# Part of a gathered weighted sum moved from TensorE to ScalarE and VectorE, and TensorE's order of work changed, in a two-layer graph kernel

### What does this kernel compute?

```python
h = jnp.maximum(_layernorm(x), 0.0)                  # x: 4096 x 256
# layer 0
node_att = softmax(h @ node_w, axis=0)
q = h @ edge_w
e = jnp.where(adj > 0, q @ q.T, NEG_BIG)
edge_att = softmax(e, axis=1)
x = x + (adj * (node_att * edge_att)) @ (h @ weight) + bias
# layer 1
h = jnp.maximum(_layernorm(x), 0.0)
A_ = adj + eye;  d = rsqrt(A_.sum(axis=1))
x = x + relu(((A_ * d[:, None] * d[None, :]) @ h) @ W)
```

### Which lines change?

- Of the six places of `z`, the first three are summed outside TensorE into a tile `SUM` (128 x 256): ScalarE multiplies the first gathered tile by its weight, VectorE adds the second and then the third with one operation each. TensorE adds the transpose of `SUM` to the remaining three products in the same bank. ScalarE makes the diagonals of places 3 and 4, VectorE only the edge matrix.
- TensorE's order within a pass is now: lists, turns, `z`, `g_edges`, `to_weights`, prefixes, the product with W0, the late products of the first stage, `by_row`, and then the codes of tile `i+4`. Up to pass 8 the codes of tile `i+3` stand where they did, between the lists and (now) `z`.
- The edge weights' result (`WT`) lies in the bank of `g_rows` and no longer in that of `by_row`'s result. The waits that guard these banks move with it.
- Four semaphores are merged into others.

```diff
+SUMMED = 3
+AHEAD0 = 8
-        WT, BR = bW[:, 0:LO], bW[:, 64:64 + LO]
+        WT, BR = bG[:, D:D + LO], bW[:, 64:64 + LO]
...
             def edge_score(t):
                 gexp.wait(v, t)
+                if t >= 1:
+                    wt_ps.wait(v, t - 1)
...
-            def diagonal(t, k):
-                if k == ADIAG:
-                    expd.wait(v, t)
-                    if t >= 2:
-                        zt_ps.wait(v, t - 2)
-                diag.by(V.tensor_scalar(DG[:, t % 2, k, :], ident[:], EX[:, t % 2, k:k + 1], None, ALU.mult))
+            def add_second(t):
+                sum_a.wait(v, t)
+                sum_b.by(V.scalar_tensor_tensor(SUM[:, t % 2, :], HJ[:, t % SLOTS, 1, :], EX[:, t % 2, 1:2], SUM[:, t % 2, :], ALU.mult, ALU.add))
+
+            def add_third(t):
+                sum_b.wait(v, t)
+                diag.by(V.scalar_tensor_tensor(SUM[:, t % 2, :], HJ[:, t % SLOTS, 2, :], EX[:, t % 2, 2:3], SUM[:, t % 2, :], ALU.mult, ALU.add))
...
@@ VectorE's loop
-                for k in range(ADIAG, KD):
-                    if c:
-                        diagonal(i - 3, k)
+                if c:
+                    add_second(i - 3)
...
                     rest(i + LEAD)
+                if c:
+                    add_third(i - 3)
...
+            def first_weighted(t):
+                expd.wait(a, t)
+                if t >= 2:
+                    zt_ps.wait(a, t - 2)
+                sum_a.by(S_.activation(SUM[:, t % 2, :], HJ[:, t % SLOTS, 0, :], ACT.Relu, scale=EX[:, t % 2, 0:1]))
...
@@ ScalarE's loop
                     exponent(i - 3)
-                    for k in range(ADIAG):
+                    first_weighted(i - 3)
+                    for k in range(SUMMED, KD):
                         diagonal(i - 3, k)
...
             def g_edges(t):
+                if t >= 2:
+                    wedge.wait(pe, t - 2)
...
             def by_row(t):
                     smask.wait(pe, t - 1)
-                    wedge.wait(pe, t - 1)
...
             def weighted(t):
                 for d in range(KC):
-                    for c in range(CH):
-                        mm = MM(bZ[:, d * P:(d + 1) * P], HJ[:, t % SLOTS, c, d * P:(d + 1) * P], DG[:, t % 2, c, :], start=c == 0, stop=c == CH - 1)
+                    MM(bZ[:, d * P:(d + 1) * P], SUM[:, t % 2, d * P:(d + 1) * P], ident[:], start=True, stop=False, is_transpose=True)
+                    for c in range(SUMMED, CH):
+                        mm = MM(bZ[:, d * P:(d + 1) * P], HJ[:, t % SLOTS, c, d * P:(d + 1) * P], DG[:, t % 2, c - SUMMED, :], start=False, stop=c == CH - 1)
...
@@ TensorE's loop
-                if i + LEAD < T:
+                if i <= AHEAD0 and i + LEAD < T:
                     codes(i + LEAD)
+                if 0 <= i - 4 < T:
+                    weighted(i - 4)
...
-                if 0 <= i - 3 < T and i < T:
+                if 0 <= i - 3 < T:
                     to_weights(i - 3)
...
-                if 0 <= i - 4 < T:
-                    weighted(i - 4)
-                if 0 <= i - 3 < T and i >= T:
-                    to_weights(i - 3)
                 if 0 <= i - 2 < T:
                     by_row(i - 2)
+                if i >= AHEAD0 and i + LEAD + 1 < T:
+                    codes(i + LEAD + 1)
```

More of the change, by code:

```diff
@@ L66 @@
 ABUF = 3
-ADIAG = 3
+SUMMED = 3
+AHEAD0 = 8
 OFTEN = 3
@@ L188, in edge_path @@
         WE = sb("WE", [P, 2])
-        DG = sb("DG", [P, 2, CH, P])
+        DG = sb("DG", [P, 2, CH - SUMMED, P])
+        SUM = sb("SUM", [P, 2, D])
         ZT = sb("ZT", [P, 2, KC, P])
@@ L245, in edge_path @@
         in_a = [sem(f"adj_in{i}") for i in range(ABUF)]
-        c_pool, c_dve, c_low, c_hj = sem("pool_constants"), sem("dve_constants"), sem("window_starts"), sem("ring_zeroed")
-        c_pow = sem("powers_made")
+        c_pool, c_dve, c_hj = sem("pool_constants"), sem("dve_constants"), sem("ring_zeroed")
         zero_in = sem("zero_rows_stored")
@@ L264, in edge_path @@
         inv, rscale = sig("row_inverse"), sig("row_scale")
-        wt_ps, wedge, diag, diag_a = sig("weights_at_edges"), sig("edge_weight"), sig("diagonals", CH - ADIAG), sig("diagonals_of_act", ADIAG)
+        wt_ps, wedge, diag, diag_a = sig("weights_at_edges"), sig("edge_weight"), sig("sums_and_edge_matrix", 2), sig("diagonals", KD - SUMMED)
+        sum_a, sum_b = sig("first_weighted"), sig("second_added")
         zt_ps, zt_sb, o_ps, x1, stat1, aggr1 = (sig(n) for n in ("z_product", "z_kept", "o_product", "x1", "stats1", "means1"))
@@ L269, in edge_path @@
         p_dve = Signal(sem("stream_placed"), 19)
-        p_ps = sem("stream_prefix")
+        p_ps = sem("stream_prefix_then_flag")
         lst2 = sig("chunk_list_steps", 4)
@@ L278, in edge_path @@
         gsoon = sem("soon_gathered")
-        end_d, end_p = sem("flag_dve"), sem("flag_turned")
+        end_d = sem("flag_dve")
         ysum, yd, turned1, y_ps, y_sb, o1_ps, o1_sb, o_add = (sig(n) for n in ("direct_summed", "y_summed", "y_turned", "y_product", "y_kept", "o1_product", "o1_kept", "o1_added"))
@@ L394, in _ @@
                 ins = V.memset(low2[:, t:t + 1], float(LOW2[t] * P))
-            ins.then_inc(c_low, 1)
+            ins.then_inc(c_dve, 1)
             V.memset(SR[:, :, L:], NOWHERE).then_inc(c_dve, 1)
@@ L563, in weighted_matrix @@
                 wedge.wait(v, t)
-                diag.by(V.tensor_scalar(DG[:, t % 2, KD, :], RT[:, t % RING, :], WE[:, t % 2:t % 2 + 1], None, ALU.mult))
+                if t >= 2:
+                    zt_ps.wait(v, t - 2)
+                diag.by(V.tensor_scalar(DG[:, t % 2, KD - SUMMED, :], RT[:, t % RING, :], WE[:, t % 2:t % 2 + 1], None, ALU.mult))
             def inverse(t):
@@ L622, in _ @@
                         ins = V.tensor_scalar(POW[:, k, :], ident[:], float(BLK << k), None, ALU.mult)
-                    ins.then_inc(c_pow, 1)
+                    ins.then_inc(edge_prod, 1)
             roots0(NGRP - 1)
@@ L719, in stream_b @@
                 step(15)
-                v.wait_ge(c_low, 1)
+                v.wait_ge(c_dve, 4)
                 p_dve.by(V.tensor_tensor(BASE2, RS2, low2[:], ALU.subtract))
@@ L778, in flag_all @@
             def flag_all():
-                v.wait_ge(end_p, 1)
+                v.wait_ge(p_ps, 2)
                 V.reduce_max(zs[0:1, 7:8], FROW, AX.X).then_inc(end_d, 1)
@@ L941, in exponent @@
                 expd.by(S_.activation(EX[:, t % 2, :], SR[:, t % 2, :], ACT.Exp, bias=MS[:, t % 2:t % 2 + 1], scale=-1.0, accum_out=es[:, t % 4:t % 4 + 1]))
-            def diagonal(t, k):
[L944 to L948, removed]
+            def first_weighted(t):
[3 more added lines that the diff above has]
+                sum_a.by(S_.activation(SUM[:, t % 2, :], HJ[:, t % SLOTS, 0, :], ACT.Relu, scale=EX[:, t % 2, 0:1]))
+            def diagonal(t, k):
+                diag_a.by(S_.activation(DG[:, t % 2, k - SUMMED, :], ident[:], ACT.Relu, scale=EX[:, t % 2, k:k + 1]))
             def keep_z(t):
@@ L1052, in _ @@
             MM = nc.tensor.matmul
-            pe.wait_ge(c_dve, 7)
+            pe.wait_ge(c_dve, 8)
             pe.wait_ge(in_e, 16)
@@ L1063, in _ @@
             mm.then_inc(edge_prod, 1)
-            pe.wait_ge(edge_prod, 4)
+            pe.wait_ge(edge_prod, 5)
             pe.wait_ge(in_n, 32)
-            pe.wait_ge(c_pow, 1)
             def turn0(t):
@@ L1222, in _ @@
                     pe.wait_ge(end_d, 7)
-                    MM(FROW, zs[:, 6:7], ident[:], start=True, stop=True).then_inc(end_p, 1)
+                    MM(FROW, zs[:, 6:7], ident[:], start=True, stop=True).then_inc(p_ps, 1)
             def gathered_sum(t):
```

### Where does the old version spend its time?

One profiled execution on the slowest core, in us unless ns is written; L12 is line 12 of the kernel. 1 busy time (PEld: TensorE's weight loads), 2 busy tenths in 40 slices (PEclk: granted clock), 3 DMA queues, 4 the chain that ended last, 5 costly groups with the idle time before them and its releaser, 6 DMA issues.

```text
span 630.7 us, 9640 instructions
## 1 busy us (share of the span) xinstructions
PE 441.5 (70%) x2520; PEld 351.5 (56%) x2520; DVE 421.8 (67%) x2199; ACT 296.2 (47%) x563; POOL 337.2 (53%) x340
## 2 busy tenths in 40 slices
PE   3465877888888888788897667622746697484576
PEld 2244655776776767667776666611435575263454
DVE  6885565898777877679776669424446586465464
ACT  6872656475675676667668344213012232212122
POOL 1033537466665655656565540753755577576751
PEclk9577786899999979999987789765858889585879
DMA  8996866688787776877864112223323334343332
GB/s 257 406 404 268 321 260 231 196 304 299 260 296 276 262 279 218 304 255 285 300 218 146 51 47 93 80 76 121 104 84 100 94 113 124 89 117 91 116 100 80
DMA packets 38652, 121.82 MB, mean 193 GB/s; under 512 B 7328, under 2 KB 25283, under 8 KB 34500
## 3 DMA queue, kind: packets, MB, share of 16 engines
q1 hardware_dynamic: 18644, 80.75, 34.8%
q0 software_dynamic: 15792, 36.23, 19.0%
q10 hardware_dynamic: 4160, 4.19, 2.0%
HBM read 115.47 MB, written 12.58 MB: 203 GB/s over the span
## 4 chain that ended last, share of the span: by engine, by line
DVE 29%; another core or an unknown queue 19%; PE 19%; issue 16%; ACT 14%; DMA 2%; DVEq 0%; ACTq 0%; SPq 0%
ACT junk L912 6%; PE lists L1232 3%; PE g_rows L1232 3%; DVE prod L525 3%; PE z L1151 2%; PE by_row L1248 2%; ACT G L960 2%; PE by_row L1083 2%; DVE st L408 1%; ACT DG L948 1%; ACT G L973 1%; PE o L1248 1%; PE code L1093 1%; DVE A L734 1%
## 5 line engine op out<-in xcount | busy, mean ns | idle before, releaser
L349 POOL DMA_INDIRECT HJ<-h_rows,NBR x192 | 194.8, 1014 | 179.8 <-DVE NBR L479 57.4
L912 ACT ACTIVATE junk<-A 128x2048 bf16<-128x2048 f32 x64 | 121.8, 1903 | 1.0
L384 POOL DMA_INDIRECT HJ<-h_rows,A x73 | 76.0, 1041 | 49.4 <-DVE A L751 28.5
L1151 PEld LDWEIGHTS z<-DG,HJ 128*128 128x128 f32 x768 | 97.7, 204 | 2.6
L1151 PE MATMUL z<-DG,HJ 128*128 128x128 f32 x768 | 96.8, 286 | 0.0
L1093 PE MATMUL code<-A,POW 128*128 128x256 bf16 x512 | 73.7, 296 | 3.4 <-issue 2.7
L525 DVE CUSTOM_DVE_ANT_0 prod<-G,HJ 128x256 f32<-128x256 f32 x160 | 64.0, 418 | 0.3 <-issue 0.3
L954 ACT COPY ZT<-z 128x256 f32<-128x256 f32 x32 | 11.9, 372 | 108.9 <-remote 89.2
L1093 PEld LDWEIGHTS code<-A,POW 128*128 128x128 bf16 x512 | 49.5, 103 | 20.6 <-issue 6.4
L1111 PE MATMUL code<-A 128*128 128x43 f16 x128 | 9.3, 194 | 57.7 <-DVE A L734 48.8
L1161 PE MATMUL o<-W,ZT 128*128 128x256 f32 x128 | 42.0, 458 | 10.3 <-ACT ZT L954 10.3
(11 more groups left out here) (199 smaller groups left out, 949.7 us busy)
## 6 DMA issues: line engine op xcount, KB each, us to landing
A<-in_adj_dram SPq DMA_DIRECT2D x32, 2048.0 KB
X<-in_x_dram SPq DMA_DIRECT2D x4, 1024.0 KB, 11.5
h_rows<-G SPq DMA_DIRECT2D x4, 1024.0 KB, 8.8
out_dram<-junk SPq DMA_DIRECT2D x32, 128.0 KB
HJ<-h_rows,NBR POOLq DMA_INDIRECT x224
h_rows<-G ACTq DMA_DIRECT2D x2, 1408.0 KB
HJ<-h_rows,A POOLq DMA_INDIRECT x73
h_rows<-G ACTq DMA_DIRECT2D x1, 1024.0 KB, 4.5
```

Source lines behind the costliest of these rows:

```text
L349: g.indirect_dma_start(out=HJ[:, t % SLOTS, c, :], out_offset=None, in_=table0, in_offset=bass.IndirectOffsetOnAxis(ap=NBR[:, t, c:c + 1], ...
L384: g.indirect_dma_start(out=HJF[:, DRING * (K2 - 1) + c % CRING, :], out_offset=None, in_=table1, in_offset=bass.IndirectOffsetOnAxis(ap=NB ...
L912: checked.by(S_.activation(junk[:], A[:, t % ABUF, j * (N // 2):(j + 1) * (N // 2)], ACT.Square, accum_out=SQ[:, t, j:j + 1]))
L1151: mm = MM(bZ[:, d * P:(d + 1) * P], HJ[:, t % SLOTS, c, d * P:(d + 1) * P], DG[:, t % 2, c, :], start=c == 0, stop=c == CH - 1)
```

### What were the times without the change?

| | us |
|---|---|
| median of 3 runs | 640.01 (638.9 to 641.57) |
| profiled execution: its own time | 632.46 |
| profiled execution: span | 630.7 |
| TensorE matmuls (PE) busy | 441.5 (70%) |
| TensorE weight loads (PEld) busy | 351.5 (56%) |
| VectorE (DVE) busy | 421.8 (67%) |
| ScalarE (ACT) busy | 296.2 (47%) |
| GpSimd (POOL) busy | 337.2 (53%) |

### What was expected?

The prediction took a ring of TensorE work ahead of VectorE's masking to bound each pass. Gains of 13 us in steady, 2 us in first and 6 us in draining passes made 21 of 640 us: 619 us, range 606 to 636 us.

### What happened to the run time?

The edit cost 9.6% of the run time.

| | before | after |
|---|---|---|
| median of 10 runs each, us | 636.97 (629.0 to 641.57) | 696.57 (690.57 to 700.79) |
| ratio after to before | | 1.096 [1.090, 1.102] |
| profiled execution: its own time, span | 632.46, 630.7 | 702.23, 700.4 |
| exponent of tile 6 to exponent of tile 28, us | 220.2 (10.01 a pass) | 272.2 (12.37 a pass) |
| exponent of the last tile, us from the start | 395.9 | 468.0 |

The change makes the kernel slower by about 60 us. All of the loss lies before the last exponent: 72.1 us, of which 17.0 fall before tile 6, 51.9 in the steady passes, and 3.2 in the last three.

The account below looks back on a forecast made before the run.

Parts of the forecast that it names:

- What bounds a pass: VectorE's masking (line 544) waits 2.63 us, about every second pass, for TensorE's scores behind weights, W0 product and z; pass 9.44 us.
- GpSimd: 7.9 us a pass for six gathers, below 8.8, no new bound: GpSimd's gathers, about 1.01 us each and 0.3 us between, take 7.9 us, below the expected pass of 8.8 us.
- About 1.2 us a pass off TensorE's z: On TensorE, six of z's twelve matmuls go against two transposes: over a third of 2.84 us, about 1.2 us saved.
- Two sums of 469 ns on VectorE: On VectorE, two sums of 469 ns replace two diagonals of 287 ns, adding 0.36 us a pass.
- 0.5 us per pair of passes for the lists behind the codes: Allowance of 0.5 us a pair of passes for a wait on the lists, which now come behind the codes.
- Gain of 13 us in the steady passes: Ten steady pairs gain 1.3 us each: 2.5 us of waiting back, less 0.7 for sums and 0.5 for lists.
- 2 us and 6 us gained at the beginning and in the draining: First passes, codes in their old place, give 2 us; about five draining passes give 1.2 us each, 6 us.
- The way to the other side: Strongest slower case: VectorE stalls 0.9 us a pass at edge score and lists, giving 645 us; chance of slower 0.11.
- Layer 1 untouched: The change leaves layer 1 as it was; no gain or loss is counted there.

### Why was the prediction wrong?

The measured outcome is 696.57 us against 636.97 before, ratio 1.096 [1.090, 1.102]; 619 us had been forecast. The main cause: while GpSimd issues gathers one behind the other, TensorE's completion signals that fall due late in the stretch (80 of 81 of those due after its first 6 us, none of 65 in its first 1.9 us) are held, most of them until 1 to 2 us after its end. The new order of TensorE made those stretches eleven gathers (13.9 us) long where they had been six (7.6 us), and put the neighbour lists among the held results. In the example of one pass the lists were done at 254.29 us, their signal came at 263.35, and VectorE stood still 9.01 us. From the exponent of tile 6 to that of tile 28, 41 signals were held over 5 us, against one before. Adding one wait to GpSimd, so that it begins each six gathers only behind a later z, brought the changed kernel to 639.42 us ("with GpSimd paced" below); delaying every second start in the old kernel, so that twelve gathers stand on end, took it to 714.08 us without any other part of the change.

Point by point:

- **What bounds a pass.** The prediction said that VectorE's masking waits 2.63 us for scores that TensorE makes late, behind weights, the product with W0 and all of z, and that a pass of 9.44 us is this ring of work on TensorE. This is the step that failed. TensorE had done its work in time: in the pass of the kernel before that it had read, z ended at 260.22 us, and its signal came at 264.16, when GpSimd's six gathers (255.47 to 263.09) were over; the scores by row, done at 260.75 as the profile has it, were signalled at 264.20 and the masking ran at 264.23. A pass was six gathers, 7.6 us, then 1.1 us to z's signal, then 0.75 us to the next gather: 9.4 us, a ring of GpSimd and TensorE's signals. Less work on TensorE doesn't shorten it as long as z falls due in the late part of the stretch. That z's signal sets the pace shows in 18 of the 22 steady stretches, whose first gather began 0.74 or 0.75 us behind it, and it fits that the sums with TensorE's old order, six matmuls of z fewer, gained nothing (648.75 us). The profile before had a line for it that the prediction left out, the largest wait of the stage (ScalarE's copy of z, 90 to 400 us of the kernel before: total, times, longest):

```profile
ACT ZT L954 <- remote: 71.2, 22, 5.4
```

  and the matmul that it waited for had ended 3.96 us before the copy began:

```profile
264.18 0.37 ACT L954 COPY ZT<-z 128x256 f32<-128x256 f32 x1 [3.04 <-remote]
```

- **GpSimd: 7.9 us a pass for six gathers, below 8.8, no new bound.** The sum of its work was right (a gather takes 1.01 us after the change too), and the conclusion was wrong. What changed was not how much GpSimd does but when: z's signal, late in the pass, had been what kept the gathers in groups of six. Moving z early removed that pacing, and the decode for two tiles at once let eleven go together.
- **About 1.2 us a pass off TensorE's z.** Right in itself: 2.84 us became 1.7 us (254.38 to 256.10 in the changed kernel). It bought nothing: with the new order and all twelve matmuls of z kept the kernel took 704.45 us, at 12.36 us a pass against 12.37.
- **Two sums of 469 ns on VectorE.** They took 482 and 468 ns; right:

```profile
L556 DVE SCALAR_TENSOR_TENSOR SUM<-HJ,EX,SUM 128x256 f32<-128x256 f32 x32 | 15.4, 482 | 0.0
L560 DVE SCALAR_TENSOR_TENSOR SUM<-HJ,EX,SUM 128x256 f32<-128x256 f32 x32 | 15.0, 468 | 0.2
```

- **0.5 us per pair of passes for the lists behind the codes.** It was up to 9.4 us in the passes that were hit, 83.6 us in ten waits. In one such pass the codes ahead of the lists were done at 254.01 us and the lists at 254.29; what VectorE then waited for, until 263.35, was the held signal of the lists. With GpSimd paced, the same order of lists and codes made the matches wait 29.2 us in twelve waits for the lists, 2.4 us each: also without the long holds this place in the order cost more than was forecast.
- **Gain of 13 us in the steady passes.** There were 51.9 us of loss instead. With GpSimd paced the changed kernel gained 1.6 us there (218.6 against 220.2), its added wait included; no run isolates what the change would give without any hold. With the sums alone and the old order the kernel took 648.75 us, 1.021 of before.
- **2 us and 6 us gained at the beginning and in the draining.** They lost 17.0 and 3.2 us; with GpSimd paced, 7.1 and 6.3 us. No run isolates why.
- **The way to the other side.** It said that the lists behind the codes would stall VectorE by 0.9 us a pass and make it 645 us. It had the sign and the place of the wait right; the 9 us waits were in neither branch.
- **Layer 1 untouched.** Right: from the last exponent to the end 234.8 us before, 232.4 after.

Ruled out as causes: the bounds check of some gathers (700.5 us without it, same stretches, holds up to 9.4 us), the moving of the gathered rows (684.56 us with nearly none moved, holds up to 9.5 us), and the late arrival of the adjacency rows (in one pass of the changed kernel, whose codes were done at 254.01 us, they had landed at 235.8 us, 27 us ahead of the codes' signal). The lower granted clock, 0.80 and not 1.00 from 240 to 300 us, is no cause either: with GpSimd paced a pass took 9.94 us at 0.83.

The load of the adjacency rows, which runs beside the gathers of layer 0, isn't needed for the holding either, and layer 1 of the kernel before shows it. There GpSimd issues 22 gathers on end, from 434.10 to 462.32 us, and nothing loads adjacency rows. The gathers' queue from 435 to 462 us carries nearly all of the traffic (packets, MB, share):

```profile
q0 software_dynamic: 977, 2.69, 34.9%
```

A product of TensorE in that stretch ended at 450.64, and the engine that waited for it, ScalarE, began 11.5 us later:

```profile
450.26 0.38 PE L1240 MATMUL at_edges<-ident,C 128*128 128x128 f32 x2
462.19 0.37 ACT L1042 COPY ZT<-at_edges 128x256 f32<-128x256 f32 x1 [13.77 <-remote]
```

Its signal is recorded at 462.17. So the holding was in the kernel all along, also in layer 1, where the change does nothing.

Open: what in the chip holds the signals, whether GpSimd's work or the handling of the gathers' packets goes with it, when in a stretch it sets in, and why some signals pass in between. The runs show when signals come and what they come with, and nothing of the way between.

### What carries over to other kernels?

When a wait has no named releaser, or the engine named had ended microseconds before, compare the time at which the semaphore was raised with the end of the matmul before the work in front is taken for the bound. Where GpSimd issues gathers, count how many stand on end and keep that number small: a wait that seems superfluous may be what spaces them, and moving a product early in another engine's order can take it away. A result that others wait for should be due early in such a stretch or be made after it: in the kernels before and after no signal was held that fell due in the first 1.9 us, and nearly all were that fell due after 5 us (103 of 106).

### What did the runs show of the hardware?

- TensorE's completion signals were held during long runs of GpSimd's indirect gathers: up to 5.1 us in the kernel before, with stretches of six gathers (up to 7.6 us with the sums and the old order, also with six), and up to 9.4 to 10.4 us where stretches had eleven or twelve. Those that waited for the end came 1.0 to 1.5 us behind the last gather in the kernel before, and about 2.0 us (median) in the changed one, some 40 to 50 ns apart. In layer 1 of the kernel before, with 22 gathers on end, a hold lasted 11.5 us. TensorE itself went on with its next matmuls meanwhile.
- The price is of the order of a tenth of the kernel: 696.57 us and, with an added wait of GpSimd for z, 714.08 us with long stretches, 636.97 and 639.42 us with stretches of six, for the same gathers.
- A gather cost GpSimd 1.0 us and 0.3 us to the next, whether it moved its rows or hardly any (1.01 and 1.02 us on average), and 0.97 us without the bounds check.
- The Trainium skill, *SBUF — State Buffer*, section "SBUF: two separate sides", says that a DMA can't be slowed by a compute operation, and vice versa, since their ports are disjoint. No run here tests this for the data. The runs show another way in which gathers delay the engines, by the signals between them, and it stayed when hardly any rows were moved.
